# A prologue in another order: modulation first, LayerNorm between the attention units

**Profile.** How to read it: one execution, slowest core, us unless ns; L and a number is a source line. 1 busy time by engine, 2 the same in 40 slices (tenths; PEclk the granted TensorE clock), 3 DMA queues, 4 the chain that set the end, 5 groups by cost and what they waited for, 6 DMA issues and landing times.

```text
span 974.8 us, 12786 instructions
## 1 busy us (share of the span) xinstructions
PE 875.8 (90%) x4178; PEld 412.1 (42%) x4178; DVE 512.4 (53%) x507; ACT 442.0 (45%) x526; POOL 218.9 (22%) x166
## 2 busy tenths in 40 slices
PE   0266877699989999999999999999999999999998
PEld 0134333344444444554444444445444444444443
DVE  4676463479999992003999961788312112112212
ACT  7484264487777775112777751223330330330330
POOL 2001243312223230001232221132430330330330
PEclk9976788799999999999999999999999999999999
DMA  6851320022132221000223121223100001101001
GB/s 235 193 163 54 118 98 22 0 66 66 35 97 65 65 65 33 0 0 33 66 65 88 42 110 74 86 76 109 54 0 33 32 0 37 28 0 44 21 0 43
DMA packets 19452, 58.83 MB, mean 60 GB/s; under 512 B 3728, under 2 KB 5184, under 8 KB 17760
## 3 DMA queue, kind: packets, MB, share of 16 engines
q1 hardware_dynamic: 19424, 58.46, 19.3%
HBM read 53.52 MB, written 4.93 MB: 60 GB/s over the span
## 4 chain that ended last, share of the span: by engine, by line
PE 66%; issue 12%; DVE 11%; ACT 4%; DMA 3%; POOL 1%; SPq 1%; DVEq 0%; POOLq 0%; ACTq 0%
PE bank L1119 19%; PE bank L936 11%; PE bank L938 11%; PE bank L937 11%; PE lora_bank L1136 10%; DVE lora_bank L671 2%; DVE x_region L636 2%; ACT dequant_region L450 1%; DVE dequant_region L636 1%; DVE weights_region L675 1%; ACT scratch_region L478 1%; PE bank L922 1%; DMA weights_region<-lora_split 1%; PE lora_bank L931 1%; PE bank L974 1%
## 5 line engine op out<-in xcount | busy, mean ns | idle before, releaser
L394 POOL TENSOR_TENSOR hidden_region<-scratch_region,hidden_region 128x512 f32 x112 | 151.2, 1350 | 514.3 <-ACT hidden_region L495 514.3
L820 DVE SCALAR_TENSOR_TENSOR scratch_region<-bank,scratch_region 128x512 f32<-128x512 f32 x112 | 77.2, 689 | 259.1 <-PE bank L1119 146.1
L1119 PE MATMUL bank<-x_region,dequant_region 128*128 (+1 forms) x896 | 194.2, 379 | 0.6 <-DVE scratch_region L820 0.6
L636 DVE SCALAR_TENSOR_TENSOR dequant_region<-dequant_region 128x1536 f32<-128x1536 f32 x84 | 173.6, 2067 | 10.7 <-ACT dequant_region L450 9.1
L936 PE MATMUL bank<-x_region,weights_region 128*128 128x512 f16 x448 | 169.9, 379 | 10.1 <-DVE weights_region L675 10.1
L937 PE MATMUL bank<-x_region,weights_region 128*128 128x512 f16 x448 | 169.8, 379 | 0.0
L938 PE MATMUL bank<-x_region,weights_region 128*128 128x512 f16 x448 | 169.8, 379 | 0.0
L495 ACT ACTIVATE hidden_region<-scratch_region 128x512 f32 (+1 forms) x112 | 70.4, 629 | 181.3 <-DVE scratch_region L820 181.3
L1119 PEld LDWEIGHTS bank<-x_region,dequant_region 128*128 x896 | 87.6, 98 | 106.3 <-issue 1.0
L450 ACT ACTIVATE dequant_region<-z_region 128x1536 f32<-128x1536 int32 (+1 forms) x72 | 113.3, 1581 | 16.8 <-DVE x_region L636 14.7
L1136 PE MATMUL lora_bank<-down_weights_region,hidden_region 128*128 128x512 f16 x448 | 97.3, 379 | 0.0
(11 more groups left out here) (109 smaller groups left out, 873.0 us busy)
## 6 DMA issues: line engine op xcount, KB each, us to landing
dequant_region<-in_scales_m SPq DMA_DIRECT2D x28, 384.0 KB, 5.3
z_region<-in_codes_m SPq DMA_DIRECT2D x9, 768.0 KB, 6.5
x_region<-in_wmod SPq DMA_DIRECT2D x6, 1024.0 KB, 5.2
z_region<-in_codes_a SPq DMA_DIRECT2D x4, 1024.0 KB, 8.5
z_region<-in_x SPq DMA_DIRECT2D x8, 512.0 KB, 6.4
weights_region<-in_x SPq DMA_DIRECT2D x8, 512.0 KB, 3.4
weights_region<-gates SPq DMA_DIRECT2D x16, 256.0 KB, 3.6
out<-weights_region SPq DMA_DIRECT2D x16, 256.0 KB, 2.0
```

What stands on the lines that cost most here:

```text
L394: pool.tensor_tensor(dst[:, 1], hidden_row[:, s], dst[:, 0], ALU.subtract).then_inc(hid_lo, 1)
L636: return dve.scalar_tensor_tensor(dst, sq, OFFSET[f], dst, ALU.add, ALU.mult)
L820: dve.scalar_tensor_tensor(hidden_row[:, s], up_bank[s], scale, hidden_row[:, s], ALU.mult, ALU.mult)\
L1119: last = pe.matmul(bk.rearrange("p (t n) -> p t n", t=4), F_gu[:, 2 * i + s, g, k * P:(k + 1) * P], h2T[:, bass.ds(4 * tg, 4), a, k], star ...
```

**Starting point.**

| what | us or share |
|---|---|
| median of three runs | 974.93 us |
| profiled execution, its own time | 976.62 us |
| span of its trace | 974.8 us |
| TensorE busy over the span | 875.8 us (90%) |
| VectorE, ScalarE, GpSimd busy | 512.4, 442.0, 218.9 us |
| TensorE busy from 250 us to the end | 711.28 of 725 us, at a granted clock of 1.00 |
| TensorE, VectorE, ScalarE busy from 75 to 100 us | 16.16, 19.16, 12.43 us, TensorE at a granted clock of 0.69 |
| the same from 150 to 175 us | 15.16, 11.46, 12.78 us, TensorE at 0.86 |
| the same from 175 to 200 us | 20.05, 7.74, 12.40 us, TensorE at 0.80 |
| TensorE's transposes waiting for GpSimd's normalising, first 240 us | 14.8 us in 2 waits |

**Reference program.**

```python
# x: (8, 256, 512); c: (8, 512); the weights W of the attention block are 4-bit codes with a scale per 64
mod = (silu(c) @ wmod).reshape(8, 6, 1, 512)
sa, ca, ga, sb, cb, gb = mod[:, 0], ..., mod[:, 5]
ga, gb = sign(ga) * max(|ga|, 0.25), sign(gb) * max(|gb|, 0.25)
h = layernorm(x) * (1 + ca) + sa
attn = (lin(h, Wq) + lin(h, Wk) + lin(h, Wv)) / 3          # lin(h, W) = h W^T + (h A^T) B^T, W = NF4[codes] * scales
x1 = h + lin(attn, Wo)
d = lin(silu(lin(x1, Wg)) * lin(x1, Wu), Wd)               # 1792 hidden columns
x = x + ga * (x1 + d)
h2 = layernorm(x) * (1 + cb) + sb
return x + gb * ((silu(h2 Wgate^T) * (h2 Wup^T)) Wdown^T)
```

**Patch.** All six modulation weights get a buffer of their own; the first two are multiplied before the first attention unit, the other four right after its prep_attn. The scales of the output projection are loaded once for the four units. The low-rank pieces go out to memory in 4 transfers instead of 10 and come back as 8 pieces a row. The statistics of all batches, and the transposes and modulation of batches 0 to 4, stand between the attention units, in place of among the x1 steps (there two batches were done ahead). attn_high and attn_low of a unit stand at the end of the next unit in place of its middle. The work of MLP tile 0 moves up accordingly.

```diff
-        wm = view(X1, 0, f32, 2 * 4 * H).rearrange("p (s k n) -> p s k n", s=2, k=4)
+        wm = [view(reg, at, f32, 4 * H).rearrange("p (k n) -> p k n", k=4)
+              for reg, at in ((X1, 0), (X1, 8192), (HID, 16384), (HID, 24576), (DQ, 4 * MU * 4), (HID, 40960))]
+        scO = view(WD, 8192, f32, 4 * H).rearrange("p (u n) -> p u n", u=4)
...
@@ SyncE
             load_codes_a(0)
             sp.dma_start(sc_q.rearrange("p t s -> p (t s)"), scales_qkv).then_inc(scq_in, 16)
-            load_scales_a(0)
             sp.dma_start(lora_raw, lora).then_inc(lora_in, 16)
             sp.dma_start(csT.rearrange("p k b -> p (k b)"), cond).then_inc(cond_in, 16)
+            for h in range(2):
+                sp.dma_start(scO[64 * h:64 * h + 64].rearrange("p u n -> p (u n)"), ...).then_inc(sco_in, 16)
             load_codes_a(1)
-            load_scales_a(1)
             load_wmod(0)
+            sp.wait_ge(lora_split, 2)
+            for a, src in ((0, lora_hi), (1, lora_lo)):
+                sp.dma_start(lora_dram[a, 0:AT_TILES]..., src[:, 0:LC]).then_inc(lora_out, 16)
+                sp.dma_start(lora_dram[a, AT_TILES:...]..., src[0:112, LC:LW]).then_inc(lora_out, 16)
+            load_wmod(1)
+            sp.wait_ge(lora_out, 64)
+            sp.wait_ge(lora_clear, 3)
...
             load_x(0)
             load_x(1)
...
+            for n in range(2, 6):
+                load_wmod(n)
             load_codes_a(2)
             load_x(2)
             load_x(3)
-            load_wmod(2)
-            load_scales_a(2)
...
+            load_x(4)
+            load_codes_a(3)
+            load_x(5)
+            sp.wait_ge(mod_done, 6)
             load_scales(0)
             load_scales(1)
...
...
@@ ScalarE
-                if i == 1:
+                if i == 0:
                     act.wait_ge(lora_in, 16)
                     act.activation(lora_hi, lora_raw, ACT.Copy, scale=LS).then_inc(lora_split, 1)
-            for u in range(1, 4):
+            for i in range(NS):
+                square_a(1, i)
+            attn_high(0)
+            act.wait_ge(lora_out, 64)
+            for u in (2, 3):
                 for i in range(NS):
                     square_a(u, i)
-                    if i == 4:
-                        attn_high(u - 1)
...
+                    if i == 2:
+                        ln_modulate(2 * u - 4, 2 * u - 4, 0, hT, hmod1)
+                    if i == 5:
+                        ln_modulate(2 * u - 3, 2 * u - 3, 0, hT, hmod1)
+                attn_high(u - 1)
+            ln_modulate(4, 4, 0, hT, hmod1)
             square_m(0, 0, 0, codesZ)
+            square_m(0, 0, 1, codesZ)
             attn_high(3)
-            square_m(0, 0, 1, codesZ)
+            square_m(0, 0, 2, codesZ)
@@ VectorE
-            for u in range(1, 4):
-                linear_a(u)
-                product_a(u, 0)
-                product_a(u, 1)
-                attn_low(u - 1)
...
+            linear_a(1)
+            product_a(1, 0)
+            product_a(1, 1)
+            ln_first(0)
+            product_a(1, 2)
+            mod_columns(0)
+            product_a(1, 3)
+            product_a(1, 4)
+            attn_low(0)
+            product_a(1, 5)
+            linear_a(2)
+            product_a(2, 0)
+            mod_columns(1)
+            mod_row(4)
+            mod_row(5)
...
+            linear_m(0, 0, codesZ)
+            product_m(0, 0, 0)
+            ln_first(3)
             attn_low(3)
@@ TensorE
+            mod_columns(0)
+            mod_columns(1)
             pe.wait_ge(put_attn, 96)
             prep_attn(0)
-            fold(0)
-            mod_columns(0)
...
+            mod_columns(2)
+            mod_columns(3)
+            mod_rows(4)
+            mod_rows(5)
+            ln_transpose(0, xin[:, 0])
+            pe.wait_ge(modT_ready, 4)
+            pe.wait_ge(row_done, 2)
+            fold(0)
+            prep_attn(1)
+            ln_transpose(1, xin[:, 1])
+            fold(1)
+            ln_transpose(2, xin[:, 2])
+            prep_attn(2)
+            ln_transpose(3, xin[:, 3])
+            fold(2)
+            ln_transpose(4, xin[:, 0])
             prep_attn(3)
             fold(3)
             pe.wait_ge(m_lo, KT)
-            ln_transpose(2, xin[:, 2])
+            ln_transpose(5, xin[:, 1])
...
-                    b = {(0, 0): 3, (0, 2): 4, (1, 0): 5, (1, 2): 6, (2, 0): 7}.get((tg, k))
+                    b = {(0, 1): 6, (0, 3): 7}.get((tg, k))
```

More of the change, by code:

```diff
@@ L153, in adaln_kernel @@
         gate_bank, up_bank, out_bank, d_bank = bank[0:2], bank[2:4], bank[4:6], bank[0:2]
-        qkv_bank, wo_bank, row_bank, mod_bank = bank[4], bank[5], bank[6], bank[7]
+        qkv_bank, wo_bank = bank[4], bank[5]
+        mod_bank, row_bank = bank[0:2], bank[2:4]
         x1_bank = [bank[7], bank[0], bank[1]]
@@ L158, in ln_bank @@
         def ln_bank(L):
-            if isinstance(L, int) and 2 <= L < NB:
+            if isinstance(L, int) and 5 <= L < NB:
                 return bank[2:4]
@@ L168, in adaln_kernel @@
             sem, ["scq_in", "mod_done", "row_done", "modT_ready", "clamp_step", "gates_out"])
-        wmod_in = [sem("wmod_in0"), sem("wmod_in1")]
+        wmod_in = [sem(f"wmod_in{n}") for n in range(6)]
         codesA_in = [sem("codesA_in0"), sem("codesA_in1")]
-        scalesA_in = [sem("scalesA_in0"), sem("scalesA_in1")]
+        sco_in = sem("sco_in")
         codes_in = [sem("codes_in0"), sem("codes_in1")]
@@ L194, in wait @@
             eng.wait_ge(s, value)
-        PIECES = [(0, 256), (256, 256), (512, 128), (640, 64), (704, 768)]
-        def piece_at(i):
-            return sum(P * n for _, n in PIECES[:i])
+        LC, AT_TILES = 704, P * 704
+        lora_row = [lora_dram[a, 0:AT_TILES].rearrange("(r q c) -> r q c", r=R, q=8) for a in range(2)]
+        lora_tiles = [lora_dram[a, AT_TILES:AT_TILES + R * MT * 384].rearrange("(r m n) -> r m n", r=R, m=MT)
+                      for a in range(2)]
         block = ctx.enter_context(nc.Block())
@@ L217, in load_codes_a @@
                 sp.dma_start(codesA[:, u % 2], codes_a[u]).then_inc(codesA_in[u % 2], 16)
[L219 to L225, removed]
-            def load_codes(m):
[L228 to L233, removed]
+            def load_codes(m):
+                sp.wait_ge(sq_ready, NS * (m + 2) + 7)
+                sp.wait_ge(lin_done, m + 3)
                 if m == 1:
@@ L250, in load_wmod, with lora_piece @@
             def load_wmod(n):
-                if n >= 2:
-                    sp.wait_ge(mod_done, n - 1)
-                sp.dma_start(wm[:, n % 2].rearrange("p k n -> p (k n)"), wmod[n]).then_inc(wmod_in[n % 2], 16)
+                sp.dma_start(wm[n], wmod[n].rearrange("p (k n) -> p k n", k=4)).then_inc(wmod_in[n], 16)
+            def lora_piece(dst, a, c, n):
+                return sp.dma_start(dst.rearrange("r (q n) -> r q n", q=8), lora_row[a][:, :, c:c + n])
             load_codes_a(0)
@@ L256, in _ @@
             sp.dma_start(sc_q.rearrange("p t s -> p (t s)"), scales_qkv).then_inc(scq_in, 16)
-            load_scales_a(0)
             sp.dma_start(lora_raw, lora).then_inc(lora_in, 16)
             sp.dma_start(csT.rearrange("p k b -> p (k b)"), cond).then_inc(cond_in, 16)
+            for h in range(2):
+                sp.dma_start(scO[64 * h:64 * h + 64].rearrange("p u n -> p (u n)"),
+                             scales_o[h:h + 1].partition_broadcast(64).rearrange("p a n -> p (a n)"))\
+                    .then_inc(sco_in, 16)
@@ L260, in _ @@
             load_codes_a(1)
-            load_scales_a(1)
             load_wmod(0)
+            sp.wait_ge(lora_split, 2)
+            for a, src in ((0, lora_hi), (1, lora_lo)):
+                sp.dma_start(lora_dram[a, 0:AT_TILES].rearrange("(p c) -> p c", c=LC), src[:, 0:LC])\
+                    .then_inc(lora_out, 16)
+                sp.dma_start(lora_dram[a, AT_TILES:AT_TILES + R * MT * 384].rearrange("(p n) -> p n", n=768),
+                             src[0:112, LC:LW]).then_inc(lora_out, 16)
@@ L263, in _ @@
+            load_wmod(1)
+            sp.wait_ge(lora_out, 64)
+            sp.wait_ge(lora_clear, 3)
+            for g, (a, b) in enumerate(((0, 0), (1, 0), (0, 1))):
+                part = slice(R * g, R * g + R)
+                lora_piece(A_at[part], a, 0, 256).then_inc(put_attn, 16)
+                lora_piece(B_at[part], b, 256, 256).then_inc(put_attn, 16)
             load_x(0)
             load_x(1)
[L266 to L291, removed]
+            for n in range(2, 6):
+                load_wmod(n)
@@ L295, in _ @@
             load_x(3)
-            load_wmod(2)
-            load_scales_a(2)
+            for g, (a, b) in enumerate(((0, 0), (1, 0), (0, 1))):
+                part = slice(R * g, R * g + R)
+                lora_piece(A_gu[part], a, 512, 128).then_inc(put_mlp, 16)
+                lora_piece(B_dn[part], b, 640, 64).then_inc(put_mlp, 16)
```

(149 more changed lines are left out.)

2 lines of the change are left out of this document (removed).

**Predicted.** The prediction took the start of the MLP tiles to set the time, through two stretches: up to M1 and from M1 to the first MLP weights. Gains of 4 plus 16 us gave 955 us, between 938 and 966.

**After the run.** Faster: a run takes 3.2% less time than it did.

The changed kernel takes 943.39 us (median of four runs, 943.17 to 945.38) against 975.08 us for the kernel before in the same comparison; the ratio is 0.9683, 95% interval 0.9665 to 0.9702. Its profiled execution has a span of 941.4 us, before 974.8 us: 33.4 us less.

What follows compares the result with a forecast made beforehand.

Steps and rivals of the forecast that it cites:

- the x1 steps: Between M1 ready and first MLP weights: 69.7 us shrinks to 52 to 55 us, as waits for late LayerNorm go.
- the earlier low-rank pieces: Before M1: TensorE waited for them until 40.88 us; earlier splitting and fewer transfers may save 6 us.
- nothing changes once the MLP runs: From the start of the MLP tiles on: no change, so the time moves by as much as their start.
- M1 gains little: Stretch up to M1, ready at 140.25 us before: M1 at 132 to 143 us, likeliest 136, a 4 us gain.
- should the LayerNorm not bind the units: Attention units before M1: if transposes, squares and halves do not bind in a circle, M1 near 120 us, time 938 us.
- the third unit's codes: Loads before M1: behind all six modulation weights, about 12 MB at 186 to 232 GB/s, they land at 52 to 64 us.
- the LayerNorm ties the units: Units before M1: ScalarE waits for a transpose, halves for ScalarE, fold for halves; at worst 12 us or more in two units.
- the low end: Whole kernel: 938 us, with M1 near 120 us, if the circle of transposes, squares and halves does not bind.

**Why the prediction held, and which of its terms did not.**

The main cause of the measured gain is that the modulation's matmuls no longer stand behind the folds on TensorE. Before, VectorE, whose products make M1 (the folded attention matrix), waited 18.2 us for them in two waits, and behind the second one the modulation rows held back TensorE's first transposes, for which ScalarE waited 18.3 us ahead of its part of the last unit. With the LayerNorm alone put back to its old place, the changed kernel still took only 954.3 us, about 19 us less than before; with the modulation put back behind the folds as well it took 971.4 us and was only 0.3% faster than the kernel before. VectorE's two waits were there again (17.9 us), ScalarE's wait for the transposes grew from 10.0 to 24.9 us, and M1 came 18.4 us later. Which of the two paths would have been enough by itself was not tried, nor was the modulation moved to the front alone, without the other changes. The second cause is the LayerNorm's move, which gave 23.7 us after M1 and took 13.0 us ahead of it, some 11 us net (954.3 us without it, 943.4 us with it).

Put in a ladder, by the moment when M1 is ready: 140.3 us before; 136.0 us with the buffers, the other changed loads, the earlier low-rank pieces and the late halves; 117.7 us with the modulation first; 130.7 us with the LayerNorm between the units. From M1 to the first MLP weights it is 69.7, 68.9, 69.7 and 46.0 us. After that 764.8 us follow, before and after the change alike.

Point by point:

- That nothing changes once the MLP runs, and that the time moves with its start: right, to 0.1 us.
- That the x1 steps, the sixteen that apply M1, would lose their waits for late LayerNorm, and the slow matmuls behind them: right in mechanism. The term was mis-sized: 52 to 55 us were estimated for the stretch, it took 45.98 us. Sixteen steps of 2.6 us make 41.5 us, to which some 10 us were added for transposes and the low-rank tile; all that stood beside the steps came to 4.5 us. The 23.7 us gained are 14.8 us of waits for GpSimd and 8.8 us of TensorE's busy time, three transposes fewer and matmuls at full clock. That the MLP work drawn ahead was not the reason is shown by the LayerNorm put back alone: 69.72 us again.
- That M1 gains little, at 132 to 143 us with 136 us as the likeliest: it came at 130.7 us. This is the step that failed, for the gain was sought in the wrong place. The prediction gave it to the earlier low-rank pieces (6 us) and never priced the modulation's new place: VectorE's 18.2 us of waiting for it, which the list of waits of before shows, stood in no term. The low-rank sums did start 8.1 us earlier. Putting their transfers back cost 6.7 us of M1, measured without the LayerNorm between the units, though through the second modulation weight, which then goes out later and which the sums follow without a gap. With the modulation behind the folds, pieces, buffers and halves together gave M1 only 4.3 us (in that kernel the first MLP codes also came later, and ScalarE waited 2.4 us for them). The figure it gave for M1 should the LayerNorm not bind the units, near 120 us, was close to the 117.7 us measured without the LayerNorm there, but of these 20 us only the 6 us of the pieces had a source.
- That the third unit's codes would land at 52 to 64 us behind 12 MB of other loads: wrong. ScalarE had them at 44.4 us. The rate was the mean of stretches of the kernel before in which the DMA engines were nearly idle for part of the time (busy for 18% from 20 to 25 us) or moved the small low-rank pieces among others (196 GB/s from 30 to 35 us, busy for 91%); in the changed kernel the mean up to 44.4 us was 320 GB/s, and where the large loads followed without a gap 416 GB/s. Nor would a late landing have cost what was feared: with two buffers in place of six the codes came at 57.6 us, and M1 slipped by 3.1 us.
- That the LayerNorm ties the units to TensorE's transposes and the halves: right in kind; having it there costs M1 13.0 us. VectorE has 6.0 us more work until M1 (92.52 us with the LayerNorm there, 86.54 us without) and 7.0 us more idle time: its waits for ScalarE's squares are 19.9 us against 8.0, its waits for the modulation rows shorter. ScalarE has 9.0 us more work (88.69 against 79.69), and between squares it waited for the LayerNorm 8.9 us for a transpose, as predicted, but 17.9 us for GpSimd, which the prediction did not name. The transpose was late because the last four modulation weights ran ahead of it on TensorE, from 38.80 to 57.74 us: the modulation, moved forward, costs something there too. GpSimd's normalising accounts for only 3.4 us of M1: with an eighth of the columns M1 came that much earlier and ScalarE's waits for GpSimd were gone, but its waits for transposes grew to 21.7 us. How the rest of the 13.0 us divides was not tried.

So the direction was right and the total fell inside the range, which reached down to 938 us, though both terms came out too small: 16 us were forecast after M1 and 23.7 measured, 4 us ahead of it and 9.6 measured; 20 us in all, against 31.7. That the total still fell inside is in part luck: the low end stood for a LayerNorm that does not bind the units, yet it did bind them, and the time came near that end because a wait that had no price went and because the x1 steps took less than estimated.

**What to carry to other kernels.**

List what the engine that carries the chain waits for, and price every line of that list against the new order, small work too: here two groups of matmuls of 3.7 us each, placed behind folds on TensorE that waited for VectorE, made VectorE wait 18 us. Work moved out of one stretch is paid for where it lands, so take the difference of both ends (23.7 us against 13.0). A transfer rate read from a stretch in which the queue had nothing to send for part of the time, or sent small pieces, is no limit for large loads; take it from one in which large loads follow without a gap.

**What the hardware showed unexpectedly.**

The load queue moved far more than the 186 to 232 GB/s on which the prediction rested. A stretch of the changed kernel in which it was never idle (ends, length, busy us of TensorE, its weight loads, VectorE, ScalarE and GpSimd, TensorE's clock, DMA share, GB/s):

```profile
30.00:40.00 10.00, 10.00 (x39) 6.61 (x39) 9.72 (x15) 7.91 (x6) 0.52 (x1) 1.00 1.00 416
```

That is 416 GB/s. The Trainium skill, page "DMA: Bandwidth & Descriptors", section "Where 436 GB/s comes from", puts the ceiling of the on-chip memory's ports at about 435 GB/s; this stretch stays just below it. The same section of the Trainium skill says that for transfers between the chip's large memory and the on-chip memory a lower limit of about 358 GB/s binds; these loads went past it, and the measurement decides.

GpSimd's instructions took longer while VectorE was busy. Its timeline in the changed kernel, the power and the four normalising instructions of two pairs of batches:

```profile
72.17 2.98 POOL L361 TENSOR_TENSOR constants_region<-constants_region 128x4 f32<-128x4 f32 x1 [8.13 <-DVE constants_region L708]
75.26 8.35 POOL L368 TENSOR_SCALAR z_region<-z_region,constants_region 128x512 f32<-128x512 f32 x4
...
123.28 1.01 POOL L361 TENSOR_TENSOR constants_region<-constants_region 128x4 f32<-128x4 f32 x1 [9.43 <-DVE constants_region L708]
124.40 3.02 POOL L368 TENSOR_SCALAR z_region<-z_region,constants_region 128x512 f32<-128x512 f32 x4
```

From 72 to 84 us VectorE was running its products almost without a gap, and the power took 2.98 us and the four instructions 8.35 us; from 123 to 127 us VectorE was mostly waiting, and they took 1.01 and 3.02 us. The Trainium skill, page "SBUF — State Buffer", section "Who interferes with whom", says that a VectorE instruction with two inputs in the on-chip memory contends with a GpSimd instruction that reads it. VectorE's products have two such inputs, and the trace agrees: the normalising took 2.8 times as long beside them. No run took VectorE's products away alone.
